# The variance step of a graph kernel's message pass: eps joins the square part's addition, the guard joins the halving

## The chip, the core and the metric

The kernel runs on one core of a Trainium2 chip. The core's engines work side by side and meet at semaphores: TensorE (PE, matmuls; PEld are its weight loads), VectorE (DVE), ScalarE (ACT), GpSimd (POOL) and SyncE (SP, which here only issues DMAs). The metric is the device time of one execution in microseconds (us); lower is better.

## What is computed

A graph network layer on 12,500 nodes and 412,500 edges (self loops included), then two graph convolutions. The change touches only the normalisation of the edge messages in the first layer. Cut to that, the reference is:

```python
msg_in = jnp.concatenate([x[row], edge_attr], axis=-1)
h = msg_in @ W1 + b1                      # 256 features for each edge
mu = jnp.mean(h, axis=-1, keepdims=True)
var = jnp.var(h, axis=-1, keepdims=True)
h = (h - mu) * jax.lax.rsqrt(var + EPS) * g1 + be1      # EPS = 1e-05
h = jax.nn.gelu(h, approximate=False)
msg = h @ W2 + b2
agg = jax.ops.segment_sum(msg, col, num_segments=x.shape[0])
```

## The kernel before

The pass in question is `message_pass` (L461). Edges come in groups of 1024 (128 partitions by TG = 8 tiles), 404 groups in all, and each engine has its own hand-written loop over them, four groups (RING) to an iteration. A group's number modulo 4 is called k; groups with k = 0 and 2 are "even", the others "odd", and an even step with the odd step after it is called a pair here (some 202 pairs).

**GpSimd** gathers the node rows of a group (L564) some groups ahead. **TensorE**, for each group, multiplies the edge attributes by weights into `msg_ps_e` (L581, chunks 0 and 1 and later chunks 2 and 3 through two buffers), sums earlier groups' messages by node (`msg_ps_sum`, L593), and multiplies the marks of the group before (`msg_ps_count`, L609), which count edges for the convolutions later. Its order is fixed in the code: chunks 0 and 1, a part of the sums, up to three counts, chunks 2 and 3, then counts and sums in turn. **ScalarE** scales half of the tiles by `msg_rstd` (L849), applies the gelu (L858) and moves the counts out of PSUM (L869).

**VectorE** has the most to do. In each step it adds `msg_ps_e` to the gathered rows in four "joins" (`join`, L653; the third join takes chunk 2), multiplies and reduces for the variance (`var_products` L659, `var_dot` L663), adds the square part that the gathered row holds (`var_row` L667), and adds EPS and applies a maximum with EPS (`var_eps` L671). `add` (L453) adds a group's sums to the window in SBUF. `place` (L707) writes a one-hot, `scale` (L716) and `shift` (L726) write hidden features, `mark_rows` (L738, even steps only) and `mark_codes` (L751) write the marks that TensorE counts with.

The inverse square root is taken once for two groups, in the even step, by an integer first guess and three Newton rounds on 128 x 16 values: `root_shift` (L677 halves with a minus sign, L678 shifts the bits of the variance), `root_guess` (L683), and `root_square` (L690), `root_times` (L694), `root_step` (L701) three times; the last writes `msg_rstd`. Each waits by semaphore for the one before. In `even_step` (L755) these small instructions are laid between the large ones by hand, and `msg_rstd` must be there before `scale`, `shift` and the marks of the same step. VectorE's instructions run in the order in which they are written.

## Time and profile before

| | us |
|---|---|
| median of three runs | 9133.37 |
| lowest and highest | 9126.61, 9138.29 |
| profiled execution | 9167.65 |
| its span | 9165.9 |
| message pass in it, from the first join of group 0 to that of group 403 | some 4860 (238 to 5097) |

The profiled execution is 34 us above the median of the runs. The profile gives each engine's instructions with their start and duration and, for idle time, what ended it. The pages' views used are the busy time by stretch of the span, the waits, the timeline of one engine, and the TensorE clock that was granted in a stretch (1.00 is 2.4 GHz, 0.50 is 1.2 GHz). An instruction of VectorE is listed with its full duration, and the next can start some 0.08 us before it ends, so costs are read from start to start.

### The profile page before, as it was taken

The page shows a single profiled execution, that of the slowest core. Times are in us where ns is not written, and L with a number is a line of the kernel's source. Part 1 is how long each engine was busy: PE and PEld are TensorE (multiplying, and loading weights), DVE is VectorE, ACT ScalarE, POOL GpSimd, SP SyncE. Part 2 cuts the span into 40 slices and gives each one's busy share as a digit, 9 for nine tenths or more (in the row PEclk, how much of TensorE's full clock was granted, in tenths as well). Part 3 has the DMA queues.
Part 4 walks back from the last instruction along what each step waited for, and adds up shares of the span by engine and source line. Part 5 has one row for each costly group of instructions (what it writes and reads, how often), then busy time and mean ns, then how long its engine had stood idle before and what let it go on. Part 6 is the DMA issues. An engine that isn't in the chain of part 4 may idle for free. (4 is left out here: it accounts for less than half of the span.)

```text
span 9165.9 us, 178640 instructions
## 1 busy us (share of the span) xinstructions
PE 7585.8 (83%) x42663; PEld 3591.6 (39%) x42663; DVE 5705.2 (62%) x15055; ACT 3291.9 (36%) x7108; POOL 5517.7 (60%) x5563
## 2 busy tenths in 40 slices
PE   4788888888888888888888659999998399999981
PEld 3333333333333333333333534444444244444441
DVE  5899999999999999999999661111111311111114
ACT  2566666666666666666666340000000200000002
POOL 0666666666666666666666127666665176666650
PEclk9788888888888888888888879999999699999995
DMA  5666666666666666666666548777778387777782
GB/s 199 184 208 201 205 208 206 201 202 208 205 196 208 207 206 200 206 208 205 198 207 210 188 154 256 250 243 242 251 241 209 117 265 249 249 255 253 248 215 96
DMA packets 1012555, 1938.65 MB, mean 212 GB/s; under 512 B 243126, under 2 KB 845487, under 8 KB 998320
## 3 DMA queue, kind: packets, MB, share of 16 engines
q1 hardware_dynamic: 687702, 1145.09, 36.9%
q0 software_dynamic: 266496, 757.95, 29.7%
q10 hardware_dynamic: 57920, 30.22, 1.1%
q8 instruction: 221, 3.62, 0.2%
q14 instruction: 216, 1.77, 0.1%
HBM read 1536.63 MB, written 396.02 MB: 211 GB/s over the span
## 5 line engine op out<-in xcount | busy, mean ns | idle before, releaser
L564 POOL DMA_INDIRECT msg_rows<-table,msg_idx x3232 | 3301.3, 1021 | 1557.2 <-issue 896.1
L1076 PE MATMUL conv_ps_dense<-conv_adj,split 128*128 128x484 bf16 x14112 | 3028.8, 373 | 169.7 <-DMA conv_adj<-counts 76.3
L1041 POOL DMA_INDIRECT conv_rows<-conv_table,conv_idx x2304 | 2197.9, 954 | 1570.5 <-issue 742.3
L609 PE MATMUL msg_ps_count<-msg_code_marks,msg_row_marks 128*128 128x363 bf16 x6666 | 1599.7, 363 | 761.0 <-DVE msg_code_marks L751 566.5
L869 ACT ACTIVATE msg_counts<-msg_ps_count 128x363 bf16<-128x363 f32 x3333 | 1541.7, 503 | 1683.7 <-PE msg_ps_count L609 1349.9
L1076 PEld LDWEIGHTS conv_ps_dense<-conv_adj,split 128*128 128x128 bf16 x14112 | 1351.3, 97 | 1720.5 <-issue 179.0
L593 PE MATMUL msg_ps_sum<-msg_hid,msg_onehot 128*64 128x257 f32 x6464 | 1803.4, 415 | 12.0 <-ACT msg_hid L858 12.0
L1099 DVE TENSOR_TENSOR cols<-cols,conv_ps_dense 128x11 f32 x2112 | 352.5, 167 | 1942.5 <-DVE cols L1099 1290.3
L653 DVE TENSOR_TENSOR msg_rows<-msg_rows,msg_ps_e 128x576 f32<-128x576 f32 x1616 | 1205.8, 746 | 187.3 <-PE msg_ps_e L581 168.2
L1675 ACT ACTIVATE cols<-cols,colc 128x896 f32<-128x896 f32 x28 | 29.1, 1041 | 3546.8 <-DVE cols L1682 3546.8
L609 PEld LDWEIGHTS msg_ps_count<-msg_code_marks,msg_row_marks 128*128 128x128 bf16 x6666 | 530.5, 103 | 1866.3 <-issue 1020.6
L593 PEld LDWEIGHTS msg_ps_sum<-msg_hid,msg_onehot 128*64 128x64 f32 x6464 | 841.7, 146 | 846.8 <-issue 553.4
L581 PE MATMUL msg_ps_e<-wm,msg_ea_t 32*128 32x288 f32 x6464 | 893.7, 531 | 100.1 <-DVE msg_rows L653 52.4
L751 DVE TENSOR_SCALAR msg_code_marks<-ramp,code 128x1089 bf16<-128x1089 f16 x2222 | 970.1, 505 | 7.4 <-PE msg_ps_count L609 0.3
L858 ACT ACTIVATE msg_hid<-msg_hid 128x512 f32<-128x512 f32 x1616 | 912.1, 624 | 0.1
L849 ACT ACTIVATE msg_hid<-msg_rows,msg_rstd 128x256 f32<-128x256 f32 x1616 | 685.0, 496 | 196.4 <-DVE msg_rstd L701 196.4
L716 DVE SCALAR_TENSOR_TENSOR msg_hid<-msg_rows,msg_rstd,msg_ps_const 128x256 f32<-128x256 f32 x1616 | 716.0, 475 | 7.1
L581 PEld LDWEIGHTS msg_ps_e<-wm,msg_ea_t 32*128 32x128 f32 x6464 | 375.8, 214 | 488.7 <-DVE msg_rows L653 223.5
L1099 DVE TENSOR_TENSOR cols<-cols,conv_ps_near 128x64 f32 x288 | 63.9, 222 | 769.5 <-PE conv_ps_near L1063 633.1
L726 DVE TENSOR_TENSOR msg_hid<-msg_hid,msg_ps_const 128x512 f32<-128x512 f32 x808 | 517.6, 683 | 6.2
L738 DVE TENSOR_TENSOR msg_row_marks<-msg_ps_const,row_of 128x1536 bf16<-128x1536 f32 x202 | 326.5, 1616 | 0.0
L707 DVE TENSOR_TENSOR msg_onehot<-msg_ps_const,place 128x512 f32<-128x512 f32 x404 | 277.3, 686 | 4.8
(211 smaller groups left out, 3279.9 us busy)
## 6 DMA issues: line engine op xcount, KB each, us to landing
conv_adj<-counts SPq DMA_DIRECT2D x1344, 423.5 KB
counts<-msg_counts SPq DMA_DIRECT2D x101, 2964.5 KB, 11.6
msg_ea_t<-in_ea_t SPq DMA_DIRECT2D x408, 128.0 KB
msg_ea_n<-in_ea_n SPq DMA_DIRECT2D x408, 128.0 KB
msg_rows<-table,msg_idx POOLq DMA_INDIRECT x3232, 3.0
conv_rows<-conv_table,conv_idx POOLq DMA_INDIRECT x2304
msg_window<-acc SPq DMA_DIRECT2D x404, 64.2 KB
acc<-msg_window SPq DMA_DIRECT2D x404, 64.2 KB
```

Of the source, the lines that this page charges most:

```text
L564: nc.gpsimd.indirect_dma_start(rows[:, k, t, :], None, m["table"], bass.IndirectOffsetOnAxis(idx[:, k * TG + t:k * TG + t + 1], axis=0)).t ...
L581: last = nc.tensor.matmul(ps_e[:, c % 2, j, 0:TV], ea_t[r, k, t // QK, :], m["wm"][r, :], start=True, stop=True)
L593: ins = nc.tensor.matmul(ps_sum[k % 2], onehot[:, k, t, :], hid[:, k, t, :], start=(t == 0), stop=(t == TG - 1))
L609: ins = nc.tensor.matmul(ps_count[:, n % 2, 0:MW], row_marks[:, 2 * p + j, :], code_marks[:, p - PAIRS_OF[k][0], j, c * MW:(c + 1) * MW], ...
L653: nc.vector.tensor_tensor(r, r, ps_e[:, c % 2, :, 0:TV], ALU.add).then_inc(joined, 1)
L716: ins = nc.vector.scalar_tensor_tensor(out=hid[:, k, t, 0:H], in0=rows[:, k, t, 0:H], scalar=rstd[:, k % 2, t:t + 1], in1=be1, op0=ALU.mul ...
L751: nc.vector.tensor_scalar(code_marks[:, n, j, :], m["ramp"][:, :], m["code"][:, bass.ds(i * CT + (2 * p + j), 1)], None, ALU.is_equal).the ...
L849: ins = nc.scalar.activation(hid[:, k, t, 0:H], rows[:, k, t, 0:H], ACT.Identity, scale=rstd[:, k % 2, t:t + 1])
L858: nc.scalar.activation(h, h, ACT.Gelu).then_inc(activated, 1)
L869: nc.scalar.activation(counts[:, h, c * BANK_B:(c + 1) * BANK_B, p * SLOTS:(p + 1) * SLOTS], ps_count[:, n % 2, 0:MW].rearrange("p (b s) - ...
L1041: nc.gpsimd.indirect_dma_start(rows[:, r, t, :], None, m["conv_table"][layer], bass.IndirectOffsetOnAxis(idx[:, r * TG + t:r * TG + t + 1] ...
L1076: last = nc.tensor.matmul(ps_dense[k][:, 0:dense], m["split"][:, c * CH_B + b, q * D:(q + 1) * D], adj[:, n % A_RING, :, :, b * SW:(b + 1) ...
```

## The change

`var_eps` is gone: `var_row` now adds EPS and the square part in one scalar_tensor_tensor and writes the variance itself. The maximum with EPS moves into the halving, now an instruction of its own, `root_half`, which computes max(var, EPS) times -0.5 for both groups and which is followed by a wait. `root_shift` shifts the bits of that halved, negative number, and the constant of `root_guess` (MAGIC) makes up for exponent and sign. The Newton part thus has 12 semaphore steps in place of 11 (with as many instructions as before), and the even step's small instructions are laid out anew.

```diff
--- before.py
+++ after.py
```profile

```
 HC = H + 1
 QK = P // ED
 EPS = 1e-5
-NEWTON = 2 + 3 * 3
+NEWTON = 3 + 3 * 3
 NB = 7
 
 PAIR = 2 * P
```profile

```
 PARTS = 3
 AFTER = (1, 3, 6, 8, 10, 13)
 FAR = -1.0e6
+MAGIC = 0x5f3759df - 0x00400000 + 0x40000000
 CT = 2 * SUB
 MARKS = 3
 PAIRS_OF = ((0, 1, 2), (3, 4, 5), (6, 7, 8), (9, 10))
```profile

```
         ea_n = sb("msg_ea_n", [P, RING, TG, ED])
         rows = sb("msg_rows", [P, RING, TG, TR])
         prod = sb("msg_prod", [P, TG, ED])
-        dot = sb("msg_dot", [P, 2, TG])
+        dot = sb("msg_dot", [P, TG])
         var = sb("msg_var", [P, 2, TG])
         half = sb("msg_half", [P, 2, TG])
         guess = sb("msg_guess", [P, 2, TG], I32)
```profile

```
                 nc.vector.tensor_tensor(prod[:, :, :], rows[:, k, :, H:TV], ea_n[:, k, :, :], ALU.mult).then_inc(stat, 1)
 
             def var_dot(s):
-                dve.wait_ge(stat, s * 3 + 1)
-                nc.vector.tensor_reduce(dot[:, 0, :], prod[:, :, :], AX.X, ALU.add).then_inc(stat, 1)
+                dve.wait_ge(stat, s * 2 + 1)
+                nc.vector.tensor_reduce(dot[:, :], prod[:, :, :], AX.X, ALU.add).then_inc(stat, 1)
 
             def var_row(s, k):
-                dve.wait_ge(stat, s * 3 + 2)
-                nc.vector.tensor_tensor(dot[:, 1, :], dot[:, 0, :], rows[:, k, :, TV], ALU.add).then_inc(stat, 1)
-
-            def var_eps(s, k):
-                dve.wait_ge(stat, s * 3 + 3)
-                nc.vector.tensor_scalar(var[:, k % 2, :], dot[:, 1, :], EPS, EPS, ALU.add, ALU.max).then_inc(var_ok, 1)
-
-
+                dve.wait_ge(stat, s * 2 + 2)
+                nc.vector.scalar_tensor_tensor(out=var[:, k % 2, :], in0=dot[:, :], scalar=EPS, in1=rows[:, k, :, TV],
+                                               op0=ALU.add, op1=ALU.add).then_inc(var_ok, 1)
+
+
+
+            def root_half(pair):
+                dve.wait_ge(var_ok, pair * 2 + 2)
+                nc.vector.tensor_scalar(half[:, :, :], var[:, :, :], EPS, -0.5, ALU.max, ALU.mult).then_inc(newton, 1)
 
             def root_shift(pair):
-                dve.wait_ge(var_ok, pair * 2 + 2)
-                nc.vector.tensor_scalar(half[:, :, :], var[:, :, :], -0.5, None, ALU.mult)
-                nc.vector.tensor_scalar(shifted[:, :, :], var[:, :, :].bitcast(I32), 1, None,
+                dve.wait_ge(newton, pair * NEWTON + 1)
+                nc.vector.tensor_scalar(shifted[:, :, :], half[:, :, :].bitcast(I32), 1, None,
                                         ALU.logical_shift_right).then_inc(newton, 1)
 
             def root_guess(pair):
-                dve.wait_ge(newton, pair * NEWTON + 1)
-                nc.vector.tensor_scalar(guess[:, :, :], shifted[:, :, :], -1.0, float(0x5f3759df), ALU.mult,
+                dve.wait_ge(newton, pair * NEWTON + 2)
+                nc.vector.tensor_scalar(guess[:, :, :], shifted[:, :, :], -1.0, float(MAGIC), ALU.mult,
                                         ALU.add).then_inc(newton, 1)
 
             roots = [guess[:, :, :].bitcast(F32), root[:, 0, :, :], root[:, 1, :, :], rstd[:, :, :]]
 
             def root_square(pair, r):
-                dve.wait_ge(newton, pair * NEWTON + (2 + 3 * r))
+                dve.wait_ge(newton, pair * NEWTON + (3 + 3 * r))
                 nc.vector.tensor_tensor(work[:, :, :], roots[r], roots[r], ALU.mult).then_inc(newton, 1)
 
             def root_times(pair, r):
-                dve.wait_ge(newton, pair * NEWTON + (3 + 3 * r))
+                dve.wait_ge(newton, pair * NEWTON + (4 + 3 * r))
                 nc.vector.tensor_tensor(work[:, :, :], work[:, :, :], half[:, :, :], ALU.mult).then_inc(newton, 1)
 
             def root_step(pair, r):
-                dve.wait_ge(newton, pair * NEWTON + (4 + 3 * r))
+                dve.wait_ge(newton, pair * NEWTON + (5 + 3 * r))
                 if r == 2:
 
                     wait_for(dve, scaled, pair * 2 * NC_CH)
```profile

```
             def even_step(s, i, k):
                 pair = i * 2 + k // 2 - 1
                 join(s, i, k, 0)
+                root_half(pair)
+                join(s, i, k, 1)
                 root_shift(pair)
-                join(s, i, k, 1)
+                place(s - 2, (k - 2) % RING)
                 root_guess(pair)
+                join(s, i, k, 2)
                 root_square(pair, 0)
-                place(s - 2, (k - 2) % RING)
+                join(s, i, k, 3)
                 root_times(pair, 0)
-                join(s, i, k, 2)
+                var_products(s, i, k)
                 root_step(pair, 0)
-                join(s, i, k, 3)
-                root_square(pair, 1)
-                var_products(s, i, k)
-                root_times(pair, 1)
                 if not isinstance(s, int):
                     add(dve, s - 4, k)
+                root_square(pair, 1)
                 var_dot(s)
+                root_times(pair, 1)
+                var_row(s, k)
                 root_step(pair, 1)
-                var_row(s, k)
                 root_square(pair, 2)
-                var_eps(s, k)
                 root_times(pair, 2)
                 root_step(pair, 2)
                 for t in range(DVE_CH * CHUNK):
```profile

```
                 shift(s - 2, kl, 2)
                 shift(s - 2, kl, 3)
                 var_row(s, k)
-                var_eps(s, k)
                 mark_codes(i, k)
 
             def step(s, i, k):
```profile

```
                     var_products(s, i, k)
                     var_dot(s)
                     var_row(s, k)
-                    var_eps(s, k)
                     if k in ROW_BATCH:
                         mark_rows(i, k)
                     mark_codes(i, k)
```profile

```
             last_pair = sh.G // 2 - 1
             add(dve, sh.G - 4, 0)
             add(dve, sh.G - 3, 1)
+            root_half(last_pair)
             root_shift(last_pair)
             root_guess(last_pair)
             for r in range(3):
```

Three places show what moves; all are VectorE's, in the loop's group k = 2 and the odd step after it. `msg_rows` are joins, `msg_half`, `msg_shifted`, `msg_guess`, `msg_work`, `msg_root` and `msg_rstd` the root, `msg_var` the variance. REGISTER_ALU and ISA rows set up or check a wait and do not reach the arithmetic.

First, the start of the even step, from the guess (before) and from the shift (now) to the third join:

```order
L683 TENSOR_SCALAR msg_guess<-msg_shifted 128x16 [waits msg_newton]
L689 REGISTER_ALU
L690 TENSOR_TENSOR msg_work<-msg_guess 128x16 [waits msg_newton]
L707 ISA [waits msg_summed]
L707 TENSOR_TENSOR msg_onehot<-msg_ps_const,place 128x512
L693 REGISTER_ALU
L694 TENSOR_TENSOR msg_work<-msg_work,msg_half 128x16 [waits msg_newton]
L651 REGISTER_ALU [waits all_gathered21,all_gathered20]
L653 TENSOR_TENSOR msg_rows<-msg_rows,msg_ps_e 128x2x288 [waits msg_ea_done]
```

```order
L679 TENSOR_SCALAR msg_shifted<-msg_half 128x16 [waits msg_newton]
L708 ISA [waits msg_summed]
L708 TENSOR_TENSOR msg_onehot<-msg_ps_const,place 128x512
L683 REGISTER_ALU
L684 TENSOR_SCALAR msg_guess<-msg_shifted 128x16 [waits msg_newton]
L652 REGISTER_ALU [waits all_gathered21,all_gathered20]
L654 TENSOR_TENSOR msg_rows<-msg_rows,msg_ps_e 128x2x288 [waits msg_ea_done]
```

The first square and the first `msg_work` product stood before the third join and now stand behind it; the guess stands behind the one-hot.

Second, the end of the root in the same step, up to `msg_rstd`:

```order
L701 SCALAR_TENSOR_TENSOR msg_root<-msg_work,msg_root 128x16 [waits msg_newton]
L666 REGISTER_ALU
L667 TENSOR_TENSOR msg_dot<-msg_dot,msg_rows 128x8 [waits msg_stat]
L689 REGISTER_ALU
L690 TENSOR_TENSOR msg_work<-msg_root 128x16 [waits msg_newton]
L670 REGISTER_ALU
L671 TENSOR_SCALAR msg_var<-msg_dot 128x8 [waits msg_stat]
L693 REGISTER_ALU
L694 TENSOR_TENSOR msg_work<-msg_work,msg_half 128x16 [waits msg_newton]
L697 REGISTER_ALU
L79 REGISTER_ALU [waits msg_newton]
L701 SCALAR_TENSOR_TENSOR msg_rstd<-msg_work,msg_root 128x16 [waits msg_scaled]
```

```order
L695 TENSOR_TENSOR msg_work<-msg_work,msg_half 128x16 [waits msg_newton]
L667 REGISTER_ALU
L668 SCALAR_TENSOR_TENSOR msg_var<-msg_dot,msg_rows 128x8 [waits msg_stat]
L698 REGISTER_ALU
L702 SCALAR_TENSOR_TENSOR msg_root<-msg_work,msg_root 128x16 [waits msg_newton]
L690 REGISTER_ALU
L691 TENSOR_TENSOR msg_work<-msg_root 128x16 [waits msg_newton]
L694 REGISTER_ALU
L695 TENSOR_TENSOR msg_work<-msg_work,msg_half 128x16 [waits msg_newton]
L698 REGISTER_ALU
L80 REGISTER_ALU [waits msg_newton]
L702 SCALAR_TENSOR_TENSOR msg_rstd<-msg_work,msg_root 128x16 [waits msg_scaled]
```

Before, the square part and EPS stood between the last root instructions; now the last four of these stand one behind the other.

Third, the end of the odd step, from the last shift to the first mark:

```order
L726 TENSOR_TENSOR msg_hid<-msg_hid,msg_ps_const 128x2x256 [waits msg_multiplied]
L666 REGISTER_ALU
L667 TENSOR_TENSOR msg_dot<-msg_dot,msg_rows 128x8 [waits msg_stat]
L670 REGISTER_ALU
L671 TENSOR_SCALAR msg_var<-msg_dot 128x8 [waits msg_stat]
L746 REGISTER_ALU
L751 ISA [waits msg_counted]
L751 TENSOR_SCALAR msg_code_marks<-ramp,code 128x1089
```

```order
L727 TENSOR_TENSOR msg_hid<-msg_hid,msg_ps_const 128x2x256 [waits msg_multiplied] x2
L667 REGISTER_ALU
L668 SCALAR_TENSOR_TENSOR msg_var<-msg_dot,msg_rows 128x8 [waits msg_stat]
L747 REGISTER_ALU
L752 ISA [waits msg_counted]
L752 TENSOR_SCALAR msg_code_marks<-ramp,code 128x1089
```

The instruction that added EPS is gone; the one that writes `msg_var` now waits only for the reduction, two shifts back.

## Rows read from the trace of the kernel before

**Rows 1.** Busy time by stretch: us, PE, PEld, DVE, ACT, POOL, PEclk, DMA share, GB/s.

```profile
238.00:5097.00 4859.00, 4050.68 (x19490) 1735.69 (x19490) 4575.55 (x11263) 2983.85 (x6530) 3297.45 (x3229) 0.85 0.66 204
```

**Rows 2.** Waits from 600 to 5000 us: total, times, longest us.

```profile
PE msg_ps_count L609 <- DVE msg_code_marks L751: 507.9, 183, 3.6
...
DVE msg_rows L653 <- PE msg_ps_e L581: 151.5, 185, 1.4
```

**Rows 3.** Timeline of VectorE, even step: start, us, line, out<-in, [idle <-releaser].

```profile
1032.83 0.76 DVE L653 TENSOR_TENSOR msg_rows<-msg_rows,msg_ps_e 128x576 f32<-128x576 f32 x1 [0.16 <-PE msg_ps_e L581]
...
1034.78 0.17 DVE L694 TENSOR_TENSOR msg_work<-msg_work,msg_half 128x16 f32<-128x16 f32 x1
1034.87 0.41 DVE L453 TENSOR_TENSOR msg_window<-msg_window,msg_ps_sum 64x257 f32<-64x257 f32 x1
1035.20 0.40 DVE L663 TENSOR_REDUCE msg_dot<-msg_prod 128x8 f32<-128x256 f32 x1
1035.53 0.16 DVE L701 SCALAR_TENSOR_TENSOR msg_root<-msg_work,msg_root 128x16 f32<-128x16 f32 x1
1035.64 0.17 DVE L667 TENSOR_TENSOR msg_dot<-msg_dot,msg_rows 128x8 f32<-128x8 f32 x1
1035.74 0.17 DVE L690 TENSOR_TENSOR msg_work<-msg_root 128x16 f32<-128x16 f32 x1
1035.86 0.17 DVE L671 TENSOR_SCALAR msg_var<-msg_dot 128x8 f32<-128x8 f32 x1
1035.96 0.18 DVE L694 TENSOR_TENSOR msg_work<-msg_work,msg_half 128x16 f32<-128x16 f32 x1
1036.27 0.17 DVE L701 SCALAR_TENSOR_TENSOR msg_rstd<-msg_work,msg_root 128x16 f32<-128x16 f32 x1
1036.48 1.65 DVE L716 SCALAR_TENSOR_TENSOR msg_hid<-msg_rows,msg_rstd,msg_ps_const 128x256 f32<-128x256 f32 x4
```

**Rows 4.** Timeline of VectorE behind the loop, root instructions back to back.

```profile
5122.95 0.17 DVE L690 TENSOR_TENSOR msg_work<-msg_root 128x16 f32<-128x16 f32 x1
5123.16 0.18 DVE L694 TENSOR_TENSOR msg_work<-msg_work,msg_half 128x16 f32<-128x16 f32 x1
```

**Rows 5.** Timeline of VectorE, end of an odd step.

```profile
1050.70 0.16 DVE L667 TENSOR_TENSOR msg_dot<-msg_dot,msg_rows 128x8 f32<-128x8 f32 x1
1050.89 0.23 DVE L671 TENSOR_SCALAR msg_var<-msg_dot 128x8 f32<-128x8 f32 x1
1051.11 1.03 DVE L751 TENSOR_SCALAR msg_code_marks<-ramp,code 128x1089 bf16<-128x1089 f16 x2
```

**Rows 6.** Timeline of TensorE: the first counts after an even step's marks.

```profile
1018.02 1.17 PE L609 MATMUL msg_ps_count<-msg_code_marks,msg_row_marks 128*128 128x363 bf16 x4 [3.46 <-DVE msg_code_marks L751]
...
1041.68 1.87 PE L609 MATMUL msg_ps_count<-msg_code_marks,msg_row_marks 128*128 128x363 bf16 x6 [2.11 <-DVE msg_code_marks L751]
```

**Rows 7.** Stretches with TensorE at half clock, columns as in rows 1.

```profile
1018.29:1025.11 6.82, 6.49 (x21) 2.47 (x19) 6.68 (x15) 3.97 (x9) 5.30 (x6) 0.50 0.74 231
1042.18:1049.01 6.83, 6.33 (x20) 2.32 (x18) 6.69 (x14) 4.08 (x9) 5.31 (x6) 0.50 0.53 154
1137.75:1147.99 10.24, 10.16 (x29) 3.90 (x30) 10.01 (x22) 5.62 (x13) 8.07 (x8) 0.50 0.53 152
1718.02:1724.84 6.82, 6.66 (x21) 2.54 (x20) 6.68 (x15) 4.11 (x9) 5.30 (x6) 0.50 0.49 153
```

**Rows 8.** Timeline of VectorE: third joins of even steps.

```profile
1056.61 0.76 DVE L653 TENSOR_TENSOR msg_rows<-msg_rows,msg_ps_e 128x576 f32<-128x576 f32 x1 [0.96 <-PE msg_ps_e L581]
...
1128.92 0.75 DVE L653 TENSOR_TENSOR msg_rows<-msg_rows,msg_ps_e 128x576 f32<-128x576 f32 x1
...
1154.02 0.76 DVE L653 TENSOR_TENSOR msg_rows<-msg_rows,msg_ps_e 128x576 f32<-128x576 f32 x1 [1.39 <-PE msg_ps_e L581]
...
1708.98 0.75 DVE L653 TENSOR_TENSOR msg_rows<-msg_rows,msg_ps_e 128x576 f32<-128x576 f32 x1
...
1732.63 0.75 DVE L653 TENSOR_TENSOR msg_rows<-msg_rows,msg_ps_e 128x576 f32<-128x576 f32 x1 [0.98 <-PE msg_ps_e L581]
```

More of the change, by code:

```diff
@@ L48 @@
 EPS = 1e-5
-NEWTON = 2 + 3 * 3
+NEWTON = 3 + 3 * 3
 NB = 7
@@ L68 @@
 FAR = -1.0e6
+MAGIC = 0x5f3759df - 0x00400000 + 0x40000000
 CT = 2 * SUB
@@ L661, in var_dot, with root_half @@
             def var_dot(s):
-                dve.wait_ge(stat, s * 3 + 1)
-                nc.vector.tensor_reduce(dot[:, 0, :], prod[:, :, :], AX.X, ALU.add).then_inc(stat, 1)
+                dve.wait_ge(stat, s * 2 + 1)
+                nc.vector.tensor_reduce(dot[:, :], prod[:, :, :], AX.X, ALU.add).then_inc(stat, 1)
             def var_row(s, k):
-                dve.wait_ge(stat, s * 3 + 2)
-                nc.vector.tensor_tensor(dot[:, 1, :], dot[:, 0, :], rows[:, k, :, TV], ALU.add).then_inc(stat, 1)
-            def var_eps(s, k):
-                dve.wait_ge(stat, s * 3 + 3)
-                nc.vector.tensor_scalar(var[:, k % 2, :], dot[:, 1, :], EPS, EPS, ALU.add, ALU.max).then_inc(var_ok, 1)
+                dve.wait_ge(stat, s * 2 + 2)
+                nc.vector.scalar_tensor_tensor(out=var[:, k % 2, :], in0=dot[:, :], scalar=EPS, in1=rows[:, k, :, TV],
+                                               op0=ALU.add, op1=ALU.add).then_inc(var_ok, 1)
+            def root_half(pair):
+                dve.wait_ge(var_ok, pair * 2 + 2)
+                nc.vector.tensor_scalar(half[:, :, :], var[:, :, :], EPS, -0.5, ALU.max, ALU.mult).then_inc(newton, 1)
             def root_shift(pair):
-                dve.wait_ge(var_ok, pair * 2 + 2)
-                nc.vector.tensor_scalar(half[:, :, :], var[:, :, :], -0.5, None, ALU.mult)
-                nc.vector.tensor_scalar(shifted[:, :, :], var[:, :, :].bitcast(I32), 1, None,
+                dve.wait_ge(newton, pair * NEWTON + 1)
+                nc.vector.tensor_scalar(shifted[:, :, :], half[:, :, :].bitcast(I32), 1, None,
                                         ALU.logical_shift_right).then_inc(newton, 1)
             def root_guess(pair):
-                dve.wait_ge(newton, pair * NEWTON + 1)
-                nc.vector.tensor_scalar(guess[:, :, :], shifted[:, :, :], -1.0, float(0x5f3759df), ALU.mult,
+                dve.wait_ge(newton, pair * NEWTON + 2)
+                nc.vector.tensor_scalar(guess[:, :, :], shifted[:, :, :], -1.0, float(MAGIC), ALU.mult,
                                         ALU.add).then_inc(newton, 1)
```

29 lines of the change are left out of this document (14 added, 15 removed).

## The prediction

> **What bounds the kernel now.** The change lies in the message pass alone, so I read the busy time by stretch first: the pass takes 4859 us of the 9166, VectorE is busy for 4575.55 of them (94%), TensorE for 4050.68, at a mean granted clock of 0.85 [rows 1]. That looks like a VectorE bound. The waits say otherwise. In the 4400 us from 600 to 5000, TensorE waited 183 times for VectorE's code marks, 507.9 us in all, and VectorE waited 185 times for TensorE's edge part at a join, 151.5 us [rows 2]. 183 is the number of pairs in that stretch: both waits come about once in each pair. So there is a loop through both engines, once a pair: the third join of the even step (released by TensorE), the rest of VectorE's even step up to its marks and the first joins of the odd step, then TensorE's counts, sums and edge parts, then the next third join. What VectorE does in the rest of the odd step and at the start of the even step lies beside TensorE's part and is covered by the wait at the third join: 0.16 us at 1032.83 [rows 3], 0.96 at 1056.61 [rows 8].
>
> **How TensorE's clock sets the length of a pair.** TensorE is idle for 3.46 or 2.11 us before the counts [rows 6], and about then its granted clock falls to 0.50 (1.2 GHz), for 6.83 us [rows 7]. These stretches keep a rhythm: from the start of one to the next it is 1042.18 - 1018.29 = 23.89 us [rows 7]. Of the spacings between one rise and the next from 300 to 5090 us, 186 are 23.9 us, 11 are 27.3, and none is between. The longer ones are those in which a stretch lasted 10.24 us instead of 6.83, as from 1137.75 [rows 7], or in which it began later by as much. The loop has settled on this rhythm, because a rise that comes earlier after the third join makes the pair shorter: rise 16.18 us after the join (1049.01 - 1032.83), pair 23.78 us; rise 15.86 after it (1724.84 - 1708.98), pair 23.65; rise 19.07 after it (1147.99 - 1128.92), pair 25.10 [rows 3, 7, 8]. Each us of the rise is worth about (25.10 - 23.78)/(19.07 - 16.18) = 0.46 us of the pair, as one expects when the same work runs at half speed for that much longer. A pair that was too long by x therefore finds the next rise earlier by x and wins about half of it back.
>
> The last of these cases also shows where this ends: had the stretch from 1137.75 been 6.83 us long, the rise would have come 15.66 us after the third join. It did not come, and the pair lost 3.41 us. At 15.86 it still came. So somewhere between 15.66 and 15.86 a rise is skipped. That is a limit of this loop with TensorE's restart where it is now.
>
> **The change, part by part.** (1) The odd step. Before: square part to EPS 0.19 us (1050.89 - 1050.70), EPS to marks 0.22 (1051.11 - 1050.89) [rows 5]. Now one instruction, which waits for a reduction two shifts back, then the marks; at 0.10 for a small instruction that waits for nothing close (1035.74 - 1035.64) [rows 3] that saves about 0.3 us. It lies behind the join that TensorE waits for, so it only lengthens the wait at the next third join. (2) The start of the even step. A square and a times leave it, and the guess no longer has its square right behind it. Two starts at 0.10 and a dependent wait (0.21 for two root instructions back to back, 5123.16 - 5122.95 [rows 4], against 0.10) make another 0.3 us. That too is before the third join and is covered. (3) Between the third join and msg_rstd, where nothing is covered. Up to the products the count of small instructions is the same. Behind them one more stands: a square before the reduction, 0.09 us (1034.87 - 1034.78) [rows 3]. From the reduction to the first scale it took 1036.48 - 1035.20 = 1.28 us, with the square part and EPS filling the time in which root instructions wait for each other [rows 3]. Now: reduction to times 0.33, times to square part 0.11, square part to step 0.10, step to square 0.21, square to times 0.21, times to step 0.31 (1036.27 - 1035.96, it waits for two semaphores), step to scale 0.21 (1036.48 - 1036.27) [rows 3, 4]: 1.48. That is 0.20 more, and with the square 0.29 us. Bounds: if the back-to-back starts overlapped like independent ones, 0.10 less twice, 0.09; if the one more wait also holds up the instructions behind it, 0.4. I take 0.29, since rows 4 show exactly this chain. (4) Half and shift, with a wait between them, have a join between them: nothing. The rest is unchanged: the adds to the window, ScalarE's scaling and gelu and the gathers keep their distance to the instructions they follow.
>
> On VectorE alone the change thus saves: per pair 0.3 + 0.3 - 0.29, some 0.3 us. On the loop it adds 0.29 us a pair.
>
> **What the loop makes of it.** TensorE's restart and all that follows come 0.29 us later after the third join. With the rise at the same place that makes a pair 0.14 us longer. To get back to 23.89 the loop would have to settle with the rise 0.14/0.46 = 0.30 us nearer to the third join: at 16.18 - 0.30 = 15.88. But the limit for a rise goes with TensorE's restart, which is 0.29 later: it is now between 15.95 and 16.15. The resting place is below the limit, so the loop cannot rest. It drops a rise, which costs 3.41 us, starts 3.4 us away from the resting place, comes nearer by a little less than half in each pair (1.8, 1.0, 0.5, 0.3, 0.15), and drops the next after five or six pairs. At 5.5, 202 pairs give 37 dropped rises against the 11 there are: 26 x 3.41 = 88 us. With seven pairs it is 29 - 11 = 18, or 61 us; with four 50 - 11 = 39, or 133 us. The profiled execution (9167.65) would go to some 9256, and the median, to which I add the same 88 us, from 9133.37 to 9221. If the undisturbed runs, 34 us shorter than the profiled one, have fewer dropped rises than its 11, the step is larger, up to 133 us.
>
> **The rivals.** (a) The lengthening counts in full and the rhythm does not matter, because TensorE's work behind the join is not half slow but late as a whole: 202 x 0.29 = 59 us, 9192. Against it: the pairs' slope of 0.46; for it: the time lost to the counts' DMA and ScalarE in single pairs. With the lower bound 0.09 it is 18 us. (b) The rhythm absorbs everything: the limit for a rise hangs on something that doesn't move with the marks, or my 0.29 is nearer to 0.1 (resting place 16.08, limit 15.75 to 15.95). Then pairs stay at 23.89 and the time at 9133, within 15 us. The 186 equal spacings speak for it. (c) Faster. VectorE is the bound after all, and the wait at the third join is only slack lent by its own odd step; then the 0.3 us per pair count, 202 x 0.3 = 61 us, 9072, and up to 90 us if independent starts are cheaper than 0.10. The 94% of rows 1 speak for it, the waits in nearly every pair [rows 2] against. It decides if the wait at the third join of k = 2 steps, 0.16 us in rows 3 and gone in some pairs (1128.92 shows none [rows 8]), is zero as a rule. The Trainium skill backs this side: its page "VectorE: DVE Perf Modes", in the section on the TRN2 errata, has each instruction pay a fixed extra latency that only fewer, larger instructions avoid, 58 cycles plus elements at 0.96 GHz; by that estimate the 404 removed instructions would be worth 404 x 0.069 = 28 us, 9105. Rows 3 show 0.10 between starts of such an instruction where nothing is waited for and 0.21 where something is, so that here the neighbour decides more than the count does. (d) The change does not do what it says is hardly possible: the listing shows one VectorE instruction fewer for each group.
>
> **How the numbers follow.** Dropped rises (25 to 135 us slower, most likely 88): 0.52. Plain lengthening (18 to 60 us): 0.26. Absorbed: 0.13. Faster: 0.09. What a measurement of this kernel can tell from no change is about 0.2%, 18 us. Of the second case's 0.26 I leave 0.02 within 0.2%. So slower 0.76, same 0.15, faster 0.09. The range must leave out no more than 2 in 10. It reaches down to 9150, above the faster case and most of the absorbed one, and up to 9275, the 133 us of four pairs to a dropped rise and a little for the profile's 34 us.
>
> **What would show it.** In the changed kernel's profile: VectorE busy less (some 404 x 0.17 us), yet the pass longer; from the third join of the even step to TensorE's first counts 0.29 us more than 8.85 (1041.68 less 1032.83, k = 2) [rows 3, 6]; TensorE's waits for marks up from 3.46 and 2.11 by as much; the wait at the third join longer in every pair; the mean granted clock below 0.85; stretches of 10.24 us, or spacings of 27.3 us, about 37 times instead of 11. I am wrong on the mechanism if the spacings of 27.3 stay near 11 while the time rises (rival a), on the size if the restart is later by less than 0.2 us, and on the sign if the waits at the third join have gone.

## The result, and the profile after

The changed kernel takes 9228.06 us (median of three runs, 9218.08 to 9234.20), 1.0103 of the kernel before, with a 95% interval of 1.008 to 1.0126: some 95 us slower (73 to 115 by the interval), where 88 were predicted.

Section 1 of the profile's page, busy time by engine, for the changed kernel:

```profile
PE 7679.1 (83%) x42663; PEld 3624.0 (39%) x42663; DVE 5628.5 (61%) x14651; ACT 3304.3 (36%) x7108; POOL 5494.5 (60%) x5563
```

VectorE has 404 instructions fewer and is busy for 77 us less (5628.5, before 5705.2), and the kernel is slower all the same. The message pass, answering to [rows 1] (first join of group 0 to that of group 403; columns as there):

```profile
234.00:5175.00 4941.00, 4153.08 (x19489) 1771.65 (x19490) 4498.53 (x10860) 2995.96 (x6530) 3269.49 (x3228) 0.85 0.64 200
```

It is 4941 us long instead of 4859, with VectorE busy for 77 us less. The waits from 600 to 5000 us, answering to [rows 2] (total, times, longest us):

```profile
PE msg_ps_count L610 <- DVE msg_code_marks L752: 548.6, 180, 3.8
...
DVE msg_rows L654 <- PE msg_ps_e L582: 288.9, 224, 1.8
```

Both waits of the loop have grown: TensorE's for the marks by 41 us, VectorE's for the edge parts by 137. The changed kernel's even step on VectorE, answering to [rows 3] (start, us, line):

```profile
1143.07 0.41 DVE L454 TENSOR_TENSOR msg_window<-msg_window,msg_ps_sum 64x257 f32<-64x257 f32 x1
1143.40 0.16 DVE L691 TENSOR_TENSOR msg_work<-msg_root 128x16 f32<-128x16 f32 x1
1143.48 0.40 DVE L664 TENSOR_REDUCE msg_dot<-msg_prod 128x8 f32<-128x256 f32 x1
1143.81 0.15 DVE L695 TENSOR_TENSOR msg_work<-msg_work,msg_half 128x16 f32<-128x16 f32 x1
1143.92 0.17 DVE L668 SCALAR_TENSOR_TENSOR msg_var<-msg_dot,msg_rows 128x8 f32<-128x8 f32 x1
1144.02 0.18 DVE L702 SCALAR_TENSOR_TENSOR msg_root<-msg_work,msg_root 128x16 f32<-128x16 f32 x1
1144.23 0.17 DVE L691 TENSOR_TENSOR msg_work<-msg_root 128x16 f32<-128x16 f32 x1
1144.44 0.18 DVE L695 TENSOR_TENSOR msg_work<-msg_work,msg_half 128x16 f32<-128x16 f32 x1
1144.74 0.18 DVE L702 SCALAR_TENSOR_TENSOR msg_rstd<-msg_work,msg_root 128x16 f32<-128x16 f32 x1
1144.95 1.66 DVE L717 SCALAR_TENSOR_TENSOR msg_hid<-msg_rows,msg_rstd,msg_ps_const 128x256 f32<-128x256 f32 x4
...
1159.18 0.16 DVE L668 SCALAR_TENSOR_TENSOR msg_var<-msg_dot,msg_rows 128x8 f32<-128x8 f32 x1
1159.26 1.74 DVE L752 TENSOR_SCALAR msg_code_marks<-ramp,code 128x1089 bf16<-128x1089 f16 x4
```

From the reduction to the first scale it is 1144.95 - 1143.48 = 1.47 us (before 1.28, worked out 1.48), and the square ahead of the reduction takes 0.08 more. At the end of the odd step the variance is followed by the marks 0.08 us later, where square part and EPS took 0.41 [rows 5], so this step is 0.33 us shorter. TensorE's first counts, answering to [rows 6]:

```profile
1126.41 1.09 PE L610 MATMUL msg_ps_count<-msg_code_marks,msg_row_marks 128*128 128x363 bf16 x3 [3.70 <-DVE msg_code_marks L752]
...
1150.16 2.17 PE L610 MATMUL msg_ps_count<-msg_code_marks,msg_row_marks 128*128 128x363 bf16 x6 [2.39 <-DVE msg_code_marks L752]
```

The second starts 1150.16 - 1141.03 = 9.13 us after its third join (before 8.85). Over all steps the median is 9.13 for k = 2 (before 8.855) and 9.41 for k = 0 (before 9.127): 0.28 later in both, and TensorE is idle for 0.27 us more ahead of them.

Half-clock stretches, columns as in [rows 7]:

```profile
1126.29:1133.11 6.82, 5.97 (x20) 2.47 (x21) 6.72 (x14) 3.97 (x9) 5.29 (x6) 0.50 0.69 217
1150.18:1160.42 10.24, 10.17 (x29) 3.90 (x30) 10.04 (x22) 5.66 (x13) 8.11 (x8) 0.50 0.52 149
1177.49:1184.31 6.82, 6.24 (x19) 2.58 (x20) 6.62 (x14) 3.04 (x7) 5.30 (x6) 0.50 0.65 179
```

The third joins of seven even steps in VectorE's timeline, answering to [rows 8]:

```profile
1019.65 0.75 DVE L654 TENSOR_TENSOR msg_rows<-msg_rows,msg_ps_e 128x576 f32<-128x576 f32 x1 [1.82 <-PE msg_ps_e L582]
1044.50 0.76 DVE L654 TENSOR_TENSOR msg_rows<-msg_rows,msg_ps_e 128x576 f32<-128x576 f32 x1 [1.48 <-PE msg_ps_e L582]
1068.76 0.76 DVE L654 TENSOR_TENSOR msg_rows<-msg_rows,msg_ps_e 128x576 f32<-128x576 f32 x1 [1.82 <-PE msg_ps_e L582]
1093.04 0.75 DVE L654 TENSOR_TENSOR msg_rows<-msg_rows,msg_ps_e 128x576 f32<-128x576 f32 x1 [0.85 <-issue]
1116.99 0.75 DVE L654 TENSOR_TENSOR msg_rows<-msg_rows,msg_ps_e 128x576 f32<-128x576 f32 x1 [1.72 <-PE msg_ps_e L582]
1141.03 0.75 DVE L654 TENSOR_TENSOR msg_rows<-msg_rows,msg_ps_e 128x576 f32<-128x576 f32 x1 [0.65 <-PE msg_ps_e L582]
1166.44 0.75 DVE L654 TENSOR_TENSOR msg_rows<-msg_rows,msg_ps_e 128x576 f32<-128x576 f32 x1 [1.82 <-PE msg_ps_e L582]
```

This is the cycle that the prediction described. The pairs are 24.85, 24.26, 24.28, 23.95, 24.04 and 25.41 us long, then it begins again. The rise comes 1133.11 - 1116.99 = 16.12 us after the join; in the next pair it would come at 1157.00, 15.97 after the join, and does not: the stretch lasts 10.24 us and the rise comes 19.39 after the join. Then 17.87 (1184.31 - 1166.44), and in the steps that follow 16.93, 16.57, 16.18, 16.12, and the next drop. From 300 to 5090 us there are 161 spacings of 23.9 us and 34 of 27.3 (before 187, one more than the prediction counts, and 11). 23 more at 3.41 us are 78 us, of the 82.5 by which the pass is longer. By itself this sum does not prove the cause: each pair holds one half-clock stretch, so any lengthening of the pass must show as more of the long spacings.

The dropped rises are not all of the kind shown above. Of the 34, 15 lie in steps with k = 2 and were due 15.52 to 16.00 us after the third join; 19 lie in steps with k = 0 and were due at 16.10 to 16.30. One of these, its third join and its stretch:

```profile
529.91 0.75 DVE L654 TENSOR_TENSOR msg_rows<-msg_rows,msg_ps_e 128x576 f32<-128x576 f32 x1 [1.71 <-PE msg_ps_e L582]
539.18:549.42 10.24, 9.73 (x29) 3.77 (x30) 10.04 (x23) 5.34 (x12) 7.87 (x8) 0.50 0.69 212
```

It was due at 549.42 - 3.41 - 529.91 = 16.10 us, where the rise at 1133.11, also with k = 0, came at 16.12. From one dropped rise to the next it is six pairs 17 times, five 5 times, four 6 times and seven 5 times.

### The profile page after: what moved, and what is told of

Same layout as the page of the kernel before. It is cut to its first block and busy times, and to the rows that moved or that the text cites. A ratio compares the mean times of both kernels' runs of the same rounds, so it can differ in the third digit from the quotient of the medians.

```text
span 9226.2 us, 177636 instructions
## 1 busy us (share of the span) xinstructions
PE 7679.1 (83%) x42663; PEld 3624.0 (39%) x42663; DVE 5628.5 (61%) x14651; ACT 3304.3 (36%) x7108; POOL 5494.5 (60%) x5563
## 5 line engine op out<-in xcount | busy, mean ns | idle before, releaser
L610 PE MATMUL msg_ps_count<-msg_code_marks,msg_row_marks 128*128 128x363 bf16 x6666 | 1634.8, 370 | 734.4 <-DVE msg_code_marks L752 621.8
L594 PE MATMUL msg_ps_sum<-msg_hid,msg_onehot 128*64 128x257 f32 x6464 | 1825.5, 419 | 12.0 <-ACT msg_hid L858 12.0
L582 PE MATMUL msg_ps_e<-wm,msg_ea_t 32*128 32x288 f32 x6464 | 936.4, 532 | 106.5 <-DVE msg_rows L654 56.1
```

Of the source, the lines that this page charges most:

```text
L582: last = nc.tensor.matmul(ps_e[:, c % 2, j, 0:TV], ea_t[r, k, t // QK, :], m["wm"][r, :], start=True, stop=True)
L594: ins = nc.tensor.matmul(ps_sum[k % 2], onehot[:, k, t, :], hid[:, k, t, :], start=(t == 0), stop=(t == TG - 1))
L610: ins = nc.tensor.matmul(ps_count[:, n % 2, 0:MW], row_marks[:, 2 * p + j, :], code_marks[:, p - PAIRS_OF[k][0], j, c * MW:(c + 1) * MW], ...
```

## The experiments

All kernels were timed beside the kernel before on the same chip. In the table "restart" is the median time from the third join to TensorE's first counts (k = 0, k = 2); "long" are the spacings of 27.3 us between rises, from 300 to 5090 us, out of some 196; "wait" is VectorE's mean wait at joins in one pair, and "own" the mean pair less that wait, both over the same 181.5 pairs of the trace. The ratio is to the kernel before, with its interval. The kernel before had medians of 9145.20 to 9155.74 us beside these kernels, 9133.37 beside the changed one; by the later ones 9228.06 is 72 to 83 us more, so that the 95 are uncertain by some 20.

| kernel | ratio | restart | long | pair | wait | own |
|---|---|---|---|---|---|---|
| before | 1 | 9.13, 8.86 | 11 | 24.11 | 0.85 | 23.26 |
| changed | 1.0103 (1.008 to 1.0126) | 9.41, 9.13 | 34 | 24.51 | 1.63 | 22.88 |
| merged instructions, old order | 0.9969 (0.9957 to 0.998) | 9.11, 8.91 | 3 | 23.93 | 0.88 | 23.05 |
| old instructions, new order | 1.0105 (1.009 to 1.0121) | 9.42, 9.16 | 35 | 24.53 | 1.34 | 23.20 |
| 4 more in the even step | 1.0101 (1.0085 to 1.0117) | 9.44, 9.17 | 35 | 24.52 | 0.92 | 23.60 |
| 2 more in the even step | 1.0095 (1.0078 to 1.0112) | 9.31, 9.11 | 32 | 24.47 | 0.95 | 23.52 |
| 1 more in the even step | 1.009 (1.0076 to 1.0103) | 9.23, 9.11 | 31 | 24.45 | 0.96 | 23.50 |
| 4 more in the odd step | 1.0005 (0.9996 to 1.0015) | 9.13, 8.91 | 10 | 24.08 | 0.51 | 23.57 |
| TensorE filled, before | 0.9864 (0.9849 to 0.9879) | - | none | 23.64 | 0.29 | 23.35 |
| TensorE filled, changed | 0.9794 (0.9781 to 0.9808) | - | none | 23.24 | 0.38 | 22.87 |
| TensorE filled, merged, old order | 0.9806 (0.9792 to 0.9819) | - | none | 23.28 | 0.27 | 23.01 |

**Which part costs: the instructions or their order?** One kernel has the changed kernel's instructions in the old order:

```diff
--- after.py
+++ e1.py
                 join(s, i, k, 1)
                 root_shift(pair)
-                place(s - 2, (k - 2) % RING)
                 root_guess(pair)
-                join(s, i, k, 2)
                 root_square(pair, 0)
-                join(s, i, k, 3)
+                place(s - 2, (k - 2) % RING)
                 root_times(pair, 0)
-                var_products(s, i, k)
+                join(s, i, k, 2)
                 root_step(pair, 0)
```

and so on down to msg_rstd, as in the kernel before.

> The change's merged instructions (one addition less per group, guard in the halving) in the layout of before: square and times stand again ahead of the third join, place and joins as before. Between third join and first scale only the EPS instruction is gone, so that square and times stand back to back there: 0.21 us for 0.23. Theory (the delay of TensorE's restart breaks the clock's rhythm): restart 8.83 to 8.86 us after the third join of k = 2 as in before (8.85), spacings of 27.3 us about as many as in before (11, range 5 to 16), time within 0.3% of 9133. Rival (something in the merged instruction or the integer guess from the halved number costs the time): time near 9228 whatever the layout. Rival (VectorE's work counts): 404 instructions less, 28 to 60 us faster.

The other has the old instructions (half and shift together, EPS by itself) in the new order.

> The instructions of before, EPS and maximum in their own instruction for each group, in the layout of the change. Theory: restart some 0.25 to 0.4 us later than 8.85 after the third join, spacings of 27.3 us 30 to 50, time 9200 to 9270. Rival (the merged instructions cost): time of before, 9133. Rival (plain lengthening): 202 x 0.3 = 60 us slower, 9193, with spacings of 27.3 us near 11.

Measured: 9126.15 us against 9152.35 for the first, 26 less; 9250.21 for the second, 98 more. So the change is two changes of opposite sign. The merge by itself gains, and the new order by itself gives the whole loss. Two figures of the first expectation missed. The restart of k = 2 steps was to stay at 8.83 to 8.86 us and is at 8.91. The long spacings were to be 5 to 16, and there are 3; 8 fewer at 3.41 us are 27 us, about the gain. The restart does not tell why they are fewer, as it did not come earlier. What did change is how often VectorE comes late to the third join, so that it need not wait there: in 22 of 100 steps with k = 2 before, in 2 of 100 here. All 11 dropped rises of the kernel before lie in such steps. So the work beside TensorE's part is not quite without price.

**Does the place on VectorE matter, or the sum of its work?** Four small instructions that nothing waits for were added to the kernel before, once ahead of the row marks of the even step (between the third join and TensorE's restart), once between the odd step's shifts and its square part. They work on 128 x 16 values (the expectation says 128 x 32). Part of the edit of the first; the lines that make room for `spare` are left out:

```diff
--- before.py
+++ e3.py
+            def fill():
+                for n in range(4):
+                    nc.vector.tensor_scalar(spare[:, n, :], m["be1b"][:, 0:2 * TG], 1.0, None, ALU.mult)
...
                     shift(s - 2, (k - 2) % RING, c)
+                fill()
                 mark_rows(i, k)
```

> The kernel of before with four small independent VectorE instructions (128 x 32 values into a spare tile, 0.08 to 0.1 us each from start to start) in the even step between the shifts and the row marks: a pure delay of 0.32 to 0.4 us between third join and restart, nothing else moved. Theory: like the change, spacings of 27.3 us 30 to 50, 80 to 140 us slower. Rival (plain lengthening): 202 x 0.35 = 70 us with spacings near 11. Rival (rhythm absorbs it): no change.

> The same four small instructions, but in the odd step between the shifts and the square part, behind the joins that TensorE waits for. Theory: covered by the wait at the next third join (0.16 to 1 us), so restart unchanged at 8.85, spacings of 27.3 us near 11, within 0.2% of 9133 (a few pairs with k = 2 have no wait to cover it, at most 20 us). Rival (VectorE's work counts, wherever it stands): as slow as the same instructions in the even step, 70 us or more.

Measured: in the even step 9241.07 us, 89 more; in the odd step 9158.08, 6 more, within what can be told from none. VectorE's own work is 0.3 us a pair longer in both; in the odd step the wait at the join paid for it (0.85 to 0.51). In the even step there are 35 long spacings, in the odd step 10.

**A slope or a step?** The same with two instructions:

> Half the pure delay: two small independent VectorE instructions in the even step in place of four, restart some 0.16 us later than 8.85. Theory: the resting place of the rise (16.18 - 0.16 = 16.02 us after the third join) lies at the upper edge of the limit (15.66 to 15.86, plus 0.16 = 15.82 to 16.02), so the loop rests only part of the time: spacings of 27.3 us between 11 and 35, 10 to 60 us slower. Rival (plain lengthening): half of the effect of four, 45 us, with spacings in proportion to the delay.

and with one:

> The kernel before with one small independent VectorE instruction between the shifts and the row marks of the even step; two of them moved TensorE's restart (k = 2) from 8.855 to 9.11 us and gave 32 spacings of 27.3 us, +0.95%, four of them no more. Rhythm theory: the time is a step, not a slope, in the restart. One instruction should move the restart by 0.09 to 0.15 us; the loop can then settle with the rise some 0.1 to 0.2 us nearer, 16.0 to 16.1 us behind the third join, just above the limit: 11 to 20 spacings of 27.3 us and 0 to 30 us more (ratio 1.000 to 1.003). Rival, plain lengthening: 0.09 to 0.15 us in 202 pairs, 18 to 30 us, with the spacings still near 11. If even one instruction gives over 28 long spacings and over 0.7%, the limit lies nearer to the resting place of before than I worked out.

Measured: 9242.05 and 9235.17 us, with 32 and 31 long spacings. Both expectations missed, since I had thought a smaller dose would be partly absorbed. By the mean of the two restarts the doses are 0.18 us (one), 0.22 (two), 0.31 (four), and the change's 0.28; the ratios are 1.009, 1.0095, 1.0101 and 1.0103. Plain lengthening would have given 202 x 0.18 = 36 us for one and 63 for four; they cost 90 (69 to 94 by the interval) and 89 (78 to 107). So a later restart costs more than its own length.

Whether it is a step was not settled. The dropped rises of these kernels lie in k = 2 steps (all 31, all 32, and 34 of 35), and by the restart of those steps alone the doses are 0.26, 0.26 and 0.31 us, hardly a choice. Between them and the 0.05 us of the fill in the odd step (10 long spacings, 6 us) nothing was measured. There can be a step in between or a steep slope.

These fills also do not repeat the changed kernel's cycle. Their rises are dropped where VectorE comes late to the third join and does not wait: all 31 and all 32 with one and two instructions, 31 of 35 with four. In the changed kernel none of the 34 is. There the rise drifts nearer from pair to pair until it is dropped.

That one instruction is not a small dose has a cause of its own: in k = 2 steps the first code mark behind it takes 0.60 us to the next, in place of 0.41, in nearly every step, so that the restart moves by 0.26 and not by 0.08. The timeline shows it (the six marks take 2.75 us, in the kernel before 2.56):

```profile
1051.69 0.17 DVE L758 TENSOR_SCALAR msg_spare<-be1b 128x16 f32<-128x16 f32 x1
1051.77 1.49 DVE L739 TENSOR_TENSOR msg_row_marks<-msg_ps_const,row_of 128x1280 bf16<-128x1280 f32 x1
1053.17 2.75 DVE L752 TENSOR_SCALAR msg_code_marks<-ramp,code 128x1089 bf16<-128x1089 f16 x6
```

**Without the half-clock stretches.** If the change costs time only while the half-clock stretches are there, it must turn into a gain once they are gone; if it lengthens the pair whatever the clock, it must stay a loss. TensorE was given work for the time in which it waits for the even step's marks (with a wait of its own, for the buffer that it writes to be free):

```diff
--- before.py
+++ e8.py
+                if k % 2:
+                    wait_for(pe, evicted, i * (3 * SUB) + (17 if k == 3 else 0))
+                    for n in range(24 if k == 1 else 14):
+                        nc.tensor.matmul(ps_count[:, 0, 0:P], m["ident"][:, :], m["ident"][:, :], start=True, stop=True)
                 count_part(0, 3)
```

> Kernel of before, with TensorE's idle time before the counts of odd steps partly filled by matmuls of a constant into the counts' buffer, which the real ones overwrite (24 for k = 1, 14 for k = 3, f32 128 x 128). Theory: if these keep the granted clock at 1.00, the rhythm goes, the pair is bound by VectorE's own work (23.9 less the waits of 0.25 to 1.16 at the third join, some 23.2 us): 202 x 0.7 = 140 us faster, mean granted clock in the pass near 1. If the clock falls all the same, time like before. Rival (rhythm is chance, the time lies in VectorE's chain): no gain in either case.

Measured: 9048.09 us against 9155.74, ratio 0.9882 (0.9865 to 0.9898), 108 less where 140 were expected. Then once more, beside the changed kernel with the same matmuls:

> The kernel before with 24 and 14 small matmuls that TensorE works through while it waits for the marks of an even step (their sums are thrown away), once more, so that the next two kernels stand beside it on the same chip: 0.988 of the kernel before, some 107 us less, as in its first runs.

> The changed kernel with the same small matmuls. Theory (the change costs time only because a loop held to the rhythm of the half-clock stretches drops more rises): without the stretches the loop through both engines is shorter than VectorE's own work, so the later restart of TensorE is covered and what is left is VectorE's saving of some 0.3 us a pair, up to 60 us less than the kernel before with the matmuls: 9000 for 9045, between 8985 and 9050, and hardly any half-clock stretch. Rival (plain lengthening, 0.28 us in every pair whatever the clock): 57 us more than the kernel before with the matmuls, some 9100.

Measured: 9023.67 and 8947.69 us (before: 9146.25). The first is 123 us less, where 107 were expected; the second lies below the range expected for it, 8985 to 9050. So with TensorE filled the same change is 76 us faster, where without it it is 95 us slower. The intervals, 0.9849 to 0.9879 and 0.9781 to 0.9808, are far apart. From the changed kernel with the matmuls, first the granted clock in 40 slices of the span (9 is 0.9 or more of full speed):

```profile
PEclk8999999999999999999999789999998799999995
```

TensorE's timeline around one wait (L628 are the added matmuls):

```profile
1036.52 5.62 PE L628 MATMUL msg_ps_count<-ident 128*128 128x128 f32 x48
1041.98 0.78 PE L610 MATMUL msg_ps_count<-msg_code_marks,msg_row_marks 128*128 128x363 bf16 x4
```

Busy time by stretch for its pass, columns as in [rows 1]:

```profile
235.00:4924.00 4689.00, 4391.98 (x27161) 2448.81 (x27162) 4487.56 (x10859) 2929.76 (x6528) 3284.82 (x3228) 0.99 0.67 211
```

The counts follow the small matmuls with no idle time here, and the clock is 0.99 in the pass instead of 0.85. VectorE's waits at joins have fallen from 1.63 us a pair to 0.38, and it is busy for 4487.56 of 4689 us (96%). So here its own work is nearly all of the pair, and what the change saves on it counts: the pair falls from 23.64 to 23.24 us, by 0.39, in 202 pairs 79 us, which is what the passes differ by (4768.4 and 4688.9). VectorE's waits in this kernel, 600 to 4900 us:

```profile
DVE msg_rows L658 <- PE msg_ps_e L582: 66.3, 90, 3.2
DVE msg_window L454 <- DMA msg_window<-acc: 19.8, 38, 1.0
```

The Trainium skill, page "TensorE: Matmul & The Clock Gate", section "Loop structure matters more than you think", says that the loop nest decides whether matmuls keep the full clock. No run here changed the loop nest. What they show is that in one and the same nest the matmuls for the result run at 0.99 once the waits are filled, at 0.85 without.

These runs do not tell the rhythm from a loop through both engines that is merely longer at half clock. At full clock TensorE's part is shorter, so either would be covered there. What speaks against plain lengthening is the size of the loss with the alternation in place: in the changed kernel, in the new order alone and with one, two and four instructions the interval lies above what 202 restarts later by so much would give (56, 61, 36, 44 and 63 us against at least 73, 82, 69, 71 and 78).

The merged instructions in the old order were tried with the same matmuls:

> The merged instructions in the even step's old order, with the same small matmuls: a candidate that should beat both kernels. Theory: VectorE's own work is the bound, 0.3 us a pair less in the odd step and some 0.1 to 0.2 less in the even step: 40 to 90 us less than the kernel before with the matmuls, 8955 to 9005. If the wait at the third join (59 us in all with the matmuls) takes up the saving instead, it stays at some 9040.

Measured: 8965.42 us, inside the range, though it was to beat both kernels and did not. It is 18 us more than the new order gives, but the intervals (0.9792 to 0.9819 and 0.9781 to 0.9808) overlap. VectorE's own work is 0.14 us a pair longer in the old order. So the new order is no worse where VectorE is the bound, and by the trace perhaps better.

**Shortening the uncovered stretch.** If a later restart costs so much, an earlier one might gain. The even group's variance work, with the add to the window, went into the odd step (shown is where it went; the same calls are taken out of the even step):

```diff
--- before.py
+++ e7.py
...
                 join(s, i, k, 1)
+                if not isinstance(s, int):
+                    add(dve, s - 5, k - 1)
+                var_products(s - 1, i, k - 1)
+                var_dot(s - 1)
                 scale(s - 2, kl, pair, 1)
                 place(s - 2, (k - 2) % RING)
+                var_row(s - 1, k - 1)
+                var_eps(s - 1, k - 1)
                 scale(s - 2, kl, pair, 2)
```

> Kernel of before, but the window add, the products, the reduction, square part and EPS of the even group are done in the odd step behind its second join, so that the stretch from third join to restart is some 0.9 us shorter; VectorE has the same instructions. Theory: the loop keeps its rhythm of 23.9 us (it cannot run at 20.5, VectorE's own work in a pair is over 22 us), rests with the rise some 17 us after the third join, far from the limit, and drops almost none: spacings of 27.3 us 0 to 4, time like 202 x 23.89 for the pass, 4826 us against 4858, some 30 us faster and not 202 x 0.9 = 180. Rival (plain length of the loop): 100 us or more faster until VectorE is the bound.

Measured: 9821.86 us, ratio 1.0732 (1.0714 to 1.075), a clear miss. Its pass is 661 us longer (5519.6 us). One of its waits from 600 to 5000 us tells most of why:

```profile
DVE msg_window L453 <- DMA msg_window<-acc: 432.5, 161, 3.9
```

So it looks in VectorE's timeline, in an odd step:

```profile
2017.22 0.50 DVE L659 TENSOR_TENSOR msg_prod<-msg_rows,msg_ea_n 128x256 f32<-128x256 f32 x1
2020.62 0.43 DVE L453 TENSOR_TENSOR msg_window<-msg_window,msg_ps_sum 64x257 f32<-64x257 f32 x1 [2.91 <-DMA msg_window<-acc]
```

The two adds to the window now stand close together, and the second waits for the window's load: a wait that the kernel before does not have, and which I had not priced. The same without moving the add:

> The kernel before; the variance work of the even group (products, reduction, square part, EPS) stands in the odd step behind its second join, but the add to the window stays where it was. In the kernel that moved both, VectorE waited 432 us for the window's load. Theory: without that wait, the stretch from the third join to the marks is some 0.9 us shorter and TensorE restarts at 8.0 us in place of 8.85 (k = 2); nearly all spacings are 23.9 us (0 to 4 of 27.3), and the pass lies at 4826 us, some 30 us less, as with the merged instructions in the old order, the rest of the 0.9 us lying in the grid or in VectorE's own work, which is not shorter. Rival (plain lengthening counts both ways): 0.9 us in each of 202 pairs less, some 180 us, as far as the waits at the third join (151 us) allow it: 100 to 150 us less.

Measured: 9186.97 us, ratio 1.0038 (1.0024 to 1.0052): 41 us slower, a miss too, though the wait for the load is gone. The restart did come earlier, by 0.56 us and not 0.9 (8.57 and 8.28), as the root's instructions now stand back to back. But VectorE's own work rose from 23.26 to 23.78 us a pair. In part that is the same reason; in part small instructions last longer (the halving of L677 0.32 us in place of 0.22, EPS of L671 0.24 in place of 0.19), for a cause that was not looked for. With waits of 0.48 left, the pair is 24.26. There are 26 long spacings, and some of 13.7 and 20.5 us, so this loop keeps no rhythm, and an earlier restart alone did not bring fewer long ones. How much of its 41 us is VectorE's longer work and how much the clock was not told apart.

## Why the prediction was right, point by point

**The bound.** Right, and shown by the odd-step and even-step fills: 0.3 us of VectorE's work costs 6 us beside TensorE's part and 89 between the third join and the restart. But taking work away beside TensorE's part was not worth nothing, as the merge in the old order shows with 26 us. The same 0.3 us became decisive the other way round once TensorE no longer limited the loop.

**VectorE's saving.** Some 0.3 us a pair was worked out; its own work fell from 23.26 to 22.88, by 0.38. The end of the odd step gave 0.33 of it (0.41 to 0.08), as worked out.

**The uncovered stretch.** 0.29 us was worked out, 0.28 measured, in both kinds of even step. That the row pairs back to back of [rows 4] would hold inside the loop was the choice that carried this: 0.21, 0.21 and 0.30 in the rows of 1144.02 to 1144.74.

**The limit and the cycle.** For k = 2 steps the limit came out where it was put, at 15.95 to 16.15 us: rises due at up to 16.00 were dropped, and the earliest that came was at 16.06 (before 15.73 and 15.87). It also goes with the restart, as the prediction supposed: counted from the restart, it lies between 6.88 and 6.95 us before and between 6.87 and 6.93 now. But k = 0 steps, where 19 of the 34 rises were dropped, do not keep to one limit: of 49 rises due there at 16.10 to 16.30, 19 were dropped and 30 came. The prediction had worked from k = 2 steps alone. Its cycle of five to six pairs is right on the average (5.7), though single ones take four to seven. The distances were to be 3.4, 1.8, 1.0, 0.5, 0.3 and 0.15 us from a resting place of 15.88; in the cycle shown they are 3.5, 2.0, 1.1, 0.7, 0.3 and 0.2, and with 0.1 the next is dropped. 37 long spacings were expected, 34 counted. The profiled execution was put at 9256 and took 9228: of those 28 us, 22 lie outside the pass, for which the profile of before has 4308 us and this one 4286. That the medians differ by 95 us, so near to 88, is in part luck: the pass alone is 82.5 us longer, and the median of before is uncertain by some 20.

**Rival (a), plain lengthening,** falls by the size of the loss, as said with the filled kernels. The sign that was named for it, long spacings near 11 while the time rises, could not have come: with one stretch in each pair, 57 us more would have shown as 17 more of them. **Rival (b)** holds for a k = 2 restart later by 0.05 us, not for 0.26. **Rival (c)** would have needed VectorE as the bound. That is the state of the filled kernels, and there its mechanism shows with 76 us, near the 61 that it was priced at. The Trainium skill's page "VectorE: DVE Perf Modes", in its section on the TRN2 errata, has a fixed cost for each instruction, by which the estimate for the instructions removed was 28 us. With TensorE filled the merge in the old order gave 58 us and the change 76: in the odd step 0.33 us went with one instruction that had waited for the one before it, where one that waits for nothing takes 0.08 to 0.10.

**What was off.** Of the signs named, the mean clock of the pass did not fall below 0.85 to two digits: a dropped rise adds 3.41 us at half clock, but lengthens the pass as well. Over the whole span it went from 0.882 to 0.878. The gain of the merge alone did not stand in the prediction as a case of its own, as the two parts were taken together. And where the absorbing ends was placed too far out: I expected one and two small instructions to be partly absorbed, and they were not, in part because they moved the k = 2 restart by 0.26 us and not by 0.1 to 0.2.

## What to carry to other kernels

Ask of each edit on the busiest engine between which two waits it lies: the same four small instructions cost 6 us, hardly to be told from nothing, beside the other engine's work, and 89 us in the stretch for which that engine waits. Where the granted clock alternates in a loop, count the spacings between its rises. If they come in a few fixed lengths, the loop is held to them, and the cost of a small delay is not in proportion: here a restart 0.26 us later cost 1%, one 0.05 us later nothing that could be told. Then first remove the alternation (here matmuls whose sums are thrown away, in the waits), and only then judge the edit: the change that lost 1% brought the best kernel of this study, 8947.69 us, 2.1% below the kernel before (with the merged instructions in the old order the intervals overlap).

## What the runs showed of the hardware

- TensorE's clock fell to half once in each pair, after waits of 3.46 and of 2.11 us alike [rows 6, 7], and it rose only at spacings of 23.9 or 27.3 us in the loops that kept the rhythm. In the kernel before with TensorE filled some 20 half-clock stretches were left. What exactly lets a rise be dropped is open, above all in k = 0 steps.
- A small VectorE instruction starts 0.08 to 0.10 us after the one before when it waits for nothing, and 0.21 us after one whose result it needs, in and out of the loop. An instruction merged away is worth the one or the other, depending on its neighbours.
- One or two added instructions made the first code mark of k = 2 steps longer, to 0.60 and 0.53 us from start to start in place of 0.41, and four did not (0.41). The time from the last shift to the second mark was thereby the same for one and two, 2.68 us (2.41 before). The cause is open.
- Removing the alternation of the clock alone was worth 1.2 to 1.4% on this kernel, more than any edit on VectorE gained.
